# Edge lists loaded first, zero fills issued later and spread, and the last aggregation's rows prepared beside its first columns

## The chip, the cores and the metric

One NeuronCore of a Trainium2 chip runs the whole program. Five engines work side by side: TensorE (PE) multiplies matrices into eight PSUM banks, VectorE (DVE) and ScalarE (ACT) do elementwise work, GpSimd (POOL) here mostly scatters single words into DRAM, and SyncE (SP) issues loads. ACT and POOL issue DMAs too. The metric is the device time of one launch in microseconds.

## The reference, cut to what matters

A graph of N = 3125 nodes with 256 features and E = 53125 directed edges, sorted by destination, goes through two networks, each with a row normalization ahead of it and a residual around it.

```python
h = relu(layernorm(x))
x = x + L0(h, edge_index, edge_weight)       # 3 layers
h = relu(layernorm(x))
x = x + L1(h, edge_index, edge_attr_64)
# L0:  h = h @ W_in + b_in;  per layer:
#      pooled = segment_sum(edge_weight[:, None] * h[col], row) + h
#      hid = relu(batchnorm(pooled @ W1 + b1)); h = relu(batchnorm(hid @ W2 + b2))
# L1:  e = relu(ea @ ee_w1 + ee_b1) @ ee_w2 + ee_b2     (self loops have ea = 0)
#      h = 2 * x + segment_sum(x[src] + e, dst)
#      h = relu(ln(h @ w1 + b1)); h = relu(ln(h @ w2 + b2)); out = relu(ln(x + h @ w3 + b3))
```

## The kernel before

The two aggregations over edges are done as products with dense matrices. `A_d` in DRAM (3200 rows by 3128 columns) holds the summed edge weights plus the identity, `C_d` holds the edge counts. Each is first filled with zeros by DMAs (the diagonal of `A_d` with ones, from `ident`), then POOL writes the nonzero words with 425 indirect DMAs of 125 words each (line 471). Since two edges may have the same place, DVE first sums equal edges: it compares the list of keys `key` with itself at 39 distances (`compare` line 606, `dupD` 618, `totD` 611, `ewD` 624), so that every place is written once. PE turns the tables (line 1307), DVE takes them as `idxA` and `wS`, and POOL starts.

**Start (0 to 201 us).** DVE clears `zt`, the edge tiles and `x_nm`, then SP loads, in this order: the destinations three times in rows of 512 (`dstQ`, `nxtQ`, `farQ`, for a test of the order), `x`, and the overlapping rows of 580 edges `dH`, `sH`, `wH` in 15 pieces, then the weights. ACT issues the 14 DMAs that fill the first 5 of the 25 row blocks of `A_d` as soon as `zt` is clear. DVE works off the order test, the windows (`first`, `relQ`, the bias rows `ee1b`), `key`, the row statistics of `x` (lines 575, 578), the flag, the row scales, and only then the 39 distances. PE waits for the windows (`q_ready`), turns them (line 1273), and then works through the 25 blocks of the input: transpose (1282), product with `W_in` (1290, 1291), ACT copying between them.

**Middle (201 to 1650 us).** POOL scatters into `A_d`, column by column in the order of destinations; a wait on `fl0` to `fl4` keeps it behind the fills of five row blocks. Meanwhile PE, ACT and DVE compute the edge network in 104 groups of 512 edges (`edges`; the sums at line 1352). ACT issues the fill of one block of `A_d` (3 DMAs) after each of the first 20 groups and one block of `C_d` (1 DMA of 1.56 MB) after each of the next 25. Then PE multiplies by `A_d` (line 1455): row block k of the first layer can be loaded once scatter 17 (128 (k + 1) + 120) / 125 has landed. The first layer takes blocks 0 to 19 first, columns 0 to 1535 (the bundle g = 0), then their other columns (g = 1), then blocks 20 to 24. Two more layers follow. The scatters into `C_d` start after those into `A_d`.

**Last aggregation (1650 to 1858 us).** Per row block: PE turns the layer output back (`turn_block`, line 1406, banks 6 and 7), DVE adds it to `x_nm` (841) and takes statistics (847, 850), ACT normalizes (1179), DVE adds a row (864), ACT rounds the high part (1184), DVE subtracts for the low part (868), PE turns the row (`turn_rows`, 1478) and DVE adds it into `S_T` (874). All 25 blocks are done, in fives, before PE begins the product with `C_d` (line 1507): 25 blocks with 12 matmuls each (g = 0, banks 0 to 5), then 25 with 16 each (g = 1, all eight banks). The first g = 1 matmuls wait for DVE to empty the banks (line 919). The means of `w1` are taken out by DVE (908, 899) after the rows. SP loads 4 MB of `w2` (line 417) right behind the last g = 0 block. The last network follows from 1858 us to the end.

```python
for j in range(SC):                    # POOL, scatters into A_d
    if rows and (j == 0 or rows_of_scatter(j) > rows_of_scatter(j - 1)):
        pool.wait_ge(S[f"fl{g}"], 16 * FILLS[g])     # g = (rows_of_scatter(j) - 1) // FG
    if j >= CLS:
        pool.wait_ge(S[f"{name}{j % CLS}"], 16 * (j // CLS))
```

Of the kernel before, what the change touches and what calls it, by code (L numbers as in the profile page):

```python
# [5 lines left out]
F32 = mybir.dt.float32  # L6
# [7 lines left out]
P = 128  # L14
N = 3125
# [44 lines left out]
FG = 5  # L60

# [29 lines left out]
def build(nc, t, out):  # L91
    with ExitStack() as ctx:
# [86 lines left out]
        def early(name, shape, dt=F32):  # L179
# [9 lines left out]
        nxtQ = early("nxtQ", [NGR, GE], I32)  # L189
        farQ = early("farQ", [NGR, GE], I32)  # L190
# [56 lines left out]
        bad = own("bad", [NGR, 4])  # L247
# [27 lines left out]
        names = """consts b1_in first_done q_clear q_in x_in s_in w_in vec_in b_in fl0 fl1 fl2 fl3 fl4 fillC flag_done dd dp pair_in keys_done dup_done turnA tabA turnC tabC g_in idx_done s_init dc tables_out  # L275
# [5 lines left out]
            tr_mm h_ready ln2_st ln2_sd ln2_nb h1_done t1_done hi_done lo_done b_mm b_done c_mm c_ev  # L281
# [30 lines left out]


        @block.sync
        def _(sp):
            sp.wait_ge(S["q_clear"], 7)
            for src, dest, lo in ((t["dst"], dstQ, 0), (t["dst"], nxtQ, 1), (t["dst"], farQ, SEG)):
                sp.dma_start(dest[0:FULLG, :], src[lo:lo + FULLG * GE].rearrange("(g e) -> g e", e=GE)
                             ).then_inc(S["q_in"], 16)
                sp.dma_start(dest[FULLG:NGR, 0:RESTG - lo], src[lo + FULLG * GE:E].rearrange("(a e) -> a e", a=1)  # L320
                             ).then_inc(S["q_in"], 16)
# [15 lines left out]
            sp.dma_start(b_in[:, :], t["L0_gnn_b_in"].rearrange("(a n) -> a n", a=1)).then_inc(S["w_in"], 16)  # L337
# [72 lines left out]
            for n, g, k in stream(L):  # L410
# [16 lines left out]
        def _(pool):  # L427
# [21 lines left out]
            pool.wait_ge(S["pair_in"], 16 * 15)  # L449
# [56 lines left out]
        def _(dve):  # L506
# [31 lines left out]

# [1070 lines left out]
```

## Time and profile before

| | us |
|---|---|
| median of 3 runs | 2431.53 |
| lowest, highest | 2429.82, 2431.66 |
| the profiled execution | 2429.92 |
| its span, first to last instruction | 2428.2 |

The span is 1.7 us shorter than the execution, which lies around it. PE is busy for 2094.2 us of the span (86%), POOL for 1041.4 (43%), DVE for 839.2 (35%), ACT for 579.0 (24%). No engine bounds the whole: the start waits for loads and then DVE, the stretch to about 776 us for POOL, and from there on for PE. Shares of busy time say little here; the places where one engine waits for another say more.

### The profile page before, as it was taken

What the parts mean: (1) busy time and instruction counts of PE and PEld (TensorE: products, weight loads), DVE (VectorE), ACT (ScalarE), POOL (GpSimd) and SP (SyncE); (2) the same over time, 40 slices, a digit from 0 to 9 for tenths busy, and PEclk for the clock granted to TensorE, in tenths of its full rate; (3) what the DMA queues carried; (4) which work ended last, traced back from release to release, by engine and by line L of the source; (5) the groups of instructions that cost most, each with busy time, mean ns of one, the idle gap of its engine ahead of it and who ended that gap; (6) DMA issues with size and microseconds to landing.
All of it is one profiled execution on the core that took longest, in us unless ns stands there. A gap on an engine that the chain in (4) does not pass through costs nothing.

```text
span 2428.2 us, 20128 instructions
## 1 busy us (share of the span) xinstructions
PE 2094.2 (86%) x6940; PEld 1198.6 (49%) x6940; DVE 839.2 (35%) x1599; ACT 579.0 (24%) x1078; POOL 1041.4 (43%) x865
## 2 busy tenths in 40 slices
PE   0495777888995999899998999995998989999995
PEld 0253454555442555344554445543787435456664
DVE  2695454566820002200003000027232134345554
ACT  0133232344200001400005000045101244334442
POOL 0005787888887737777777777200000000000000
PEclk9999998999997999999999999996899999999998
DMA  5205999422352544255551555402693000000000
GB/s 195 61 1 175 337 351 353 119 41 38 95 143 81 149 149 117 50 147 147 155 155 15 144 149 156 151 0 106 203 341 122 0 1 1 9 7 7 7 12 14
DMA packets 110201, 273.36 MB, mean 113 GB/s; under 512 B 47053, under 2 KB 74462, under 8 KB 104723
## 3 DMA queue, kind: packets, MB, share of 16 engines
q1 hardware_dynamic: 68786, 190.54, 24.2%
q10 hardware_dynamic: 14112, 80.08, 8.7%
q0 software_dynamic: 27200, 1.41, 3.4%
q8 instruction: 59, 0.97, 0.2%
q14 instruction: 44, 0.35, 0.0%
HBM read 187.32 MB, written 83.70 MB: 112 GB/s over the span
## 4 chain that ended last, share of the span: by engine, by line
PE 61%; POOL 18%; DVE 9%; issue 6%; SPq 3%; ACT 2%; DMA 1%; DVEq 0%; POOLq 0%
PE bank L1455 29%; POOL A_d L471 18%; PE bank L1540 14%; PE bank L1424 5%; PE bank L1507 5%; PE bank L1528 3%; PE bank L1561 3%; DVE eqD L606 1%; SPq L320 1%; DVE totD L611 1%; DVE ewD L624 1%; DVE dupD L618 1%; PE bank L1406 1%; SPq L332 1%; ACT PT L1135 1%
## 5 line engine op out<-in xcount | busy, mean ns | idle before, releaser
L1455 PE MATMUL bank<-ring,h_nm 128*128 128x512 f32 (+2 forms) x2100 | 805.1, 542 | 32.6 <-DMA ring<-A_d 29.7
L471 POOL DMA_INDIRECT A_d<-wS,idxA x425 | 533.4, 1255 | 325.7 <-DVE wS L648 196.5
L1455 PEld LDWEIGHTS bank<-ring,h_nm 128*128 128x128 f32 x2100 | 396.7, 191 | 406.6 <-issue 200.7
L471 POOL DMA_INDIRECT C_d<-cnt,idxC x425 | 504.4, 1187 | 166.5 <-issue 129.3
L1540 PE MATMUL bank<-za,w 128*128 128x512 f32 (+2 forms) x896 | 341.2, 543 | 12.2 <-ACT za L1221 12.2
L1540 PEld LDWEIGHTS bank<-za,w 128*128 128x128 f32 x896 | 171.2, 192 | 180.3 <-issue 133.5
L1352 PE MATMUL bank<-emb,hot 128*128 128x512 f32 x416 | 126.9, 428 | 30.9 <-issue 24.4
L796 DVE BATCH_NORM_STATS2 bst<-HT 128x6 f32<-128x512 f32 (+2 forms) x42 | 26.3, 626 | 329.0 <-ACT HT L1123 329.0
L1081 ACT ACTIVATE emb<-bank 128x512 fp32r<-128x512 f32 x208 | 113.1, 597 | 112.2 <-PE bank L1338 112.1
L666 DVE SCALAR_TENSOR_TENSOR emb<-bank,emb 128x512 fp32r<-128x512 f32 x208 | 133.3, 682 | 17.2 <-ACT emb L1081 17.2
L1160 ACT COPY PT<-bank 128x512 f32<-128x512 f32 (+2 forms) x28 | 14.9, 532 | 512.3 <-PE bank L1455 512.3
L1507 PE MATMUL bank<-ring,h1hi 128*128 128x398 f32 (+1 forms) x350 | 129.6, 370 | 4.0 <-DMA ring<-C_d 2.6
L1507 PE MATMUL bank<-ring,h1lo 128*128 128x398 f32 (+1 forms) x350 | 129.1, 369 | 0.0
L659 DVE TENSOR_TENSOR hot<-iota,relT 128x512 fp32r<-128x512 f32 x104 | 72.0, 693 | 162.2 <-PE bank L1352 128.2
L1338 PE MATMUL bank<-ee,aT 64*128 64x256 f32 x832 | 125.5, 423 | 0.0
L948 DVE TENSOR_TENSOR acc<-acc,sq 128x512 f32<-128x512 f32 (+2 forms) x84 | 52.4, 624 | 206.3 <-ACT sq L1205 206.3
L1352 PEld LDWEIGHTS bank<-emb,hot 128*128 128x128 f32 x416 | 72.5, 194 | 80.3 <-issue 70.3
L830 DVE COPY h_nm<-bank 128x256 f32<-128x256 f32 (+1 forms) x50 | 21.1, 423 | 235.4 <-PE bank L1406 235.4
L1561 PE MATMUL bank<-w,zb 128*128 128x256 f32 (+1 forms) x400 | 93.0, 393 | 8.9 <-DVE y L966 5.1
L1338 PEld LDWEIGHTS bank<-ee,aT 64*128 64x128 f32 x832 | 75.5, 196 | 45.4 <-issue 39.7
L1325 PE MATMUL bank<-ident,chunk 128*128 128x128 f32 x208 | 42.7, 288 | 59.5 <-DMA chunk<-in_edge_attr 31.6
L1561 PEld LDWEIGHTS bank<-w,zb 128*128 128x128 f32 (+1 forms) x400 | 77.5, 194 | 25.7 <-issue 8.5
(203 smaller groups left out, 1971.1 us busy)
## 6 DMA issues: line engine op xcount, KB each, us to landing
ring<-A_d SPq DMA_DIRECT2D x75, 795.0 KB, 4.4
ring<-A_d SPq DMA_DIRECT2D x75, 768.0 KB, 4.3
C_d<-zt ACTq DMA_DIRECT2D x25, 1564.0 KB, 34.4
ring<-C_d SPq DMA_DIRECT2D x25, 795.0 KB, 4.4
ring<-C_d SPq DMA_DIRECT2D x25, 768.0 KB, 4.3
chunk<-in_edge_attr SPq DMA_DIRECT2D x103, 128.0 KB, 3.0
A_d<-wS,idxA POOLq DMA_INDIRECT x425, 3.7
C_d<-cnt,idxC POOLq DMA_INDIRECT x425, 2.8
```

The source lines that it names most:

```text
L471: pool.indirect_dma_start(dram[:, :], bass.IndirectOffsetOnAxis(ap=idx[:, j:j + 1], axis=0), values[:, j:j + 1], None).then_inc(S[f"{name} ...
L659: dve.tensor_tensor(hot[:, slot, :, :], iota[:, :].unsqueeze(1).to_broadcast([P, GT, P]), relT[:, :, ds(g, 1)].to_broadcast([P, GT, P]), A ...
L666: dve.scalar_tensor_tensor(emb[:, slot, 2 * r:2 * r + 2, 1, :], bank[2 + 2 * slot + r][:, :].rearrange("p (j f) -> p j f", j=2), 0.0, emb[ ...
L1081: act.activation(emb[:, g % 2, 2 * r:2 * r + 2, 0, :], bank[2 + 2 * (g % 2) + r][:, :].rearrange("p (j f) -> p j f", j=2), ACT.Relu).then_ ...
L1338: ins = pe.matmul(pair[h][:, r * D:r * D + D], aT[h * EA:h * EA + EA, g % 2, r, :], ee1[h * EA:h * EA + EA, :], start=False, stop=r == 1)
L1352: ins = pe.matmul(bank[6 + u % 2][:, :], hot[:, g % 2, j, :], emb[:, g % 2, j % 2 * 2 + j // 2, :, :].rearrange("p h f -> p (h f)"), start ...
L1424: ins = pe.matmul(bank[o_ % 8][:, 0:n], w[:, l, kk, m * P:m * P + P], src[:, kk, c0:c0 + n], start=kk == 0, stop=kk == DH - 1)
L1455: ins = pe.matmul(bank[q][:, 0:w], h_nm[:, k, m * P:m * P + P], ring[:, n_ % NSLOT, at:at + w], start=opens, stop=closes)
L1507: ins = pe.matmul(bank[q][:, 0:w], part_[:, k, m * P:m * P + P], ring[:, n_ % NSLOT, at:at + w].bitcast(F32R), start=k == 0 and h == 0, st ...
L1528: ins = pe.matmul(bank[n_ % CB][:, 0:w], w1[:, kk, oc * P:oc * P + P], S_T[:, kk, c0:c0 + w], start=kk == 0, stop=kk == DH - 1)
L1540: ins = pe.matmul(bank[n_ % CB][:, 0:w], w2[:, kk, oc * P:oc * P + P], za[:, kk, 0:w], start=kk == 0, stop=kk == KH - 1)
L1561: ins = pe.matmul(bank[6 + b % 2][0:r, 0:D], zb[p % 2][:, kk, at:at + r], w3[:, kk, :], start=kk == 0, stop=kk == KH - 1)
```

## The change

1. **Loads.** `dH`, `sH` and `wH` are cleared first and loaded first, each in 3 DMAs instead of 5 (one of 105 rows of 580), `sH` and `dstQ` from ACT's queue. `nxtQ` and `farQ` are gone; the order test uses `dH` shifted by 1 and by 40. The wait of PE's input stage is for `W_in` and `b_in` alone.
2. **DVE's order.** `key` comes first, then the 39 distances; the order test, row statistics, row scales, windows and flag are put in before distances 6, 8, 9, 10 and 12 of the loop (dictionary `between`).
3. **Fills.** The first 14 fill DMAs wait until edges and `x` are in. The other blocks of `A_d` are issued after every third group of the edge network, those of `C_d` after every second from group 60 on, the last 3 after the stage.
4. **Last aggregation.** PE turns 9 blocks (all in bank 6), then runs block k of the product with `turn_block(k + 9)` ahead of it and `turn_rows(k + 1)` (bank 7) behind it. DVE takes one block of rows per step, 7 blocks ahead with the sum and statistics. The mean of `mb` is taken out before; the mean of `w1` still after the rows.

```diff
+            sp.wait_ge(S["q_clear"], 1)
+            load_edges(sp, t["dst"], dH)
+            sp.wait_ge(S["q_clear"], 3)
+            load_edges(sp, t["edge_weight"], wH)
+            sp.wait_ge(S["q_clear"], 5)
             sp.dma_start(x_nm[:, 0:NB - 1, :], ...
...
+            between = {6: check_order, 8: row_stats, 9: row_scales, 10: windows, 12: take_flag}
...
             for i, d in enumerate(near):
+                if i in between:
+                    between[i]()
                 if i < last:
                     compare(i + 1)
...
             act.wait_ge(S["s_init"], 1)
+            act.wait_ge(S["pair_in"], 16 * 9)
+            act.wait_ge(S["q_in"], 32)
+            act.wait_ge(S["x_in"], 32)
             for b in range(FG):
                 clear_rows(b)
...
-                    if isinstance(ps_, int) and g + FG < NB:
-                        clear_rows(g + FG)
-                    if isinstance(ps_, int) and NB <= g + FG < 2 * NB:
-                        clear_counts(g + FG - NB)
+                    if isinstance(ps_, int) and g % 3 == 0 and g // 3 + FG < NB:
+                        clear_rows(g // 3 + FG)
+                    if isinstance(ps_, int) and g >= CLEAR_AT and g % 2 == 0:
+                        clear_counts((g - CLEAR_AT) // 2)
...
+            for b in range(AHEAD + 2):
+                turn_block(L, b)
+            turn_rows(0)
+            pe.wait_ge(S["b_cen"], 2)
+            for n_, g, k in stream(L):
+                if g == 0 and k + AHEAD + 2 < NB:
+                    turn_block(L, k + AHEAD + 2)
+                add_counts(n_, g, k)
+                if g == 0 and k + 1 < NB:
+                    turn_rows(k + 1)
```

DVE at the start, before: what stands between the windows and the first distance (`L606` is the comparison).

```order
L565 TENSOR_REDUCE bad<-relQ 104x1
L566 TENSOR_SCALAR bad<-bad 104x1
L569 SCALAR_TENSOR_TENSOR key<-dH,sH 107x580
L575 BN_STATS st<-x_nm 128x6 x25
L578 BN_AGGR mv<-st 128x2 x25
L581 COPY relT<-bank 128x416
L582 COPY dstT<-bank 128x416
L583 CAST blkoff<-bank 1x52
L584 TENSOR_REDUCE bad<-bank 1x1
L585 TENSOR_SCALAR general<-bad 1x1
L588 RECIPROCAL rs<-sd 128x25
L589 SCALAR_TENSOR_TENSOR nb<-mv,rs 128x25
```

DVE at the same work, after: four instructions are one distance (`L616`, `L630`, `L621`, `L636`).

```order
L616 TENSOR_TENSOR eqD<-key 107x540
L630 TENSOR_TENSOR dupD<-dupD,eqD 107x500
L621 TENSOR_TENSOR totD<-totD,ewD 107x500
L636 TENSOR_TENSOR ewD<-eqD,wH 107x500
L578 BN_STATS st<-x_nm 128x6 x25
L581 BN_AGGR mv<-st 128x2 x25
L616 TENSOR_TENSOR eqD<-key 107x540
L630 TENSOR_TENSOR dupD<-dupD,eqD 107x500
L621 TENSOR_TENSOR totD<-totD,ewD 107x500
L636 TENSOR_TENSOR ewD<-eqD,wH 107x500
L585 RECIPROCAL rs<-sd 128x25
L586 SCALAR_TENSOR_TENSOR nb<-mv,rs 128x25
```

The statistics, which stood ahead of the whole loop, now stand inside it, and `key` (not in the piece) stands right ahead of its first comparison.

PE between the last layer and the product with `C_d`, before: all transposes, in fives, then the product.

```order
L1424 MATMUL bank<-HT,W_109 128x396 x4
L1406 MATMUL bank<-ident,PT 128x128 x20
L1478 MATMUL bank<-ident,h1t 128x128 x10
L1406 MATMUL bank<-ident,PT 128x128 x10
L1478 MATMUL bank<-ident,h1t 128x128 x10
L1406 MATMUL bank<-ident,PT 128x128 x10
L1478 MATMUL bank<-ident,h1t 128x128 x10
L1406 MATMUL bank<-ident,PT 128x128 x8
L1406 MATMUL bank<-ident,PT 53x128 x2
L1478 MATMUL bank<-ident,h1t 128x128 x20
L1489 MATMUL bank<-mb,meanm 128x16
L1507 MATMUL bank<-ring,h1hi 128x512
```

PE at the same place, after (`L1433` is `turn_block`, `L1501` is `turn_rows`, `L1518` the product).

```order
L1451 MATMUL bank<-HT,W_107 128x396 x4
L1530 MATMUL bank<-mb,meanm 128x16
L1433 MATMUL bank<-ident,PT 128x128 x18
L1501 MATMUL bank<-ident,h1t 128x128 x2
L1433 MATMUL bank<-ident,PT 128x128 x2
L1518 MATMUL bank<-ring,h1hi 128x512
```

Ten blocks are turned back and one row block is turned ahead of the first matmul of the product, where 25 and 25 were.

DVE at that place, before and then after: `L841` and `L860` are the sum, `L847` and `L863` the statistics.

```order
L841 TENSOR_TENSOR x_nm<-x_nm,bank 128x256 x5
L847 BN_STATS st<-x_nm 128x6 x5
L850 BN_AGGR mv<-st 128x2 x5
L855 RECIPROCAL rs<-sd 128x5
L856 SCALAR_TENSOR_TENSOR nb<-mv,rs 128x5
```

```order
L860 TENSOR_TENSOR x_nm<-x_nm,bank 128x256
L863 BN_STATS st<-x_nm 128x6
L868 BN_AGGR mv<-st 128x2 x5
L882 TENSOR_TENSOR t1t<-h1t,r_eb_132 128x256
L886 TENSOR_TENSOR h1lo<-t1t,h1hi 128x256
L892 SCALAR_TENSOR_TENSOR S_T<-bank,eps_148,S_T 128x2x128
```

One block's sum and statistics now stand in each step beside the three operations of a block seven back, where five blocks of the one and five of the other took turns.

## Rows read from the trace of the kernel before

**Rows 1.** Timeline, 0 to 125 us: start, us, engine, line, operation [idle before <-releaser].
```profile
1.82 2.67 DVE L517 MEMSET zt<- 128x3128 f32 x1 [1.67 <-issue]
...
12.02 0.21 DVE L535 COPY pairs<-ident 104x104 f32<-104x104 f32 x1
...
53.19 0.43 DVE L540 CAST dstF<-dstQ 104x512 f32<-104x512 int32 x1 [40.96 <-DMA farQ<-in_dst]
...
79.17 0.28 DVE L554 CAST ee1b<-b_row 1x256 fp32r<-1x256 f32 x1 [20.33 <-DMA b_row<-in_L_gnn_ee_b]
...
84.17 0.97 PE L1273 MATMUL bank<-ident,relQ 104*128 104x104 f32 x4 [26.05 <-DVE bad L566]
...
84.93 8.26 DVE L575 BATCH_NORM_STATS2 st<-x_nm 128x6 f32<-128x256 f32 x25
...
94.91 0.56 DVE L581 COPY relT<-bank 128x416 f32<-128x416 f32 x1
...
97.04 1.35 DVE L606 TENSOR_TENSOR eqD<-key 107x540 f32<-107x540 f32 x2
...
97.90 1.09 PE L1282 MATMUL bank<-ident,h_nm 128*128 128x128 f32 x4 [11.61 <-ACT h_nm L1045]
```

**Rows 2.** Timeline of PE, 180 to 215 us: end of the input stage, turning of the tables.
```profile
184.13 1.22 PE L1291 MATMUL bank<-b_in,one_row 1*128 1x256 f32 x2
197.15 1.14 PE L1307 MATMUL bank<-ident,tbl 107*125 107x107 f32 x4 [11.80 <-DVE tbl L641]
```

**Rows 3.** POOL's scatters by source line: duration ns min/median/max, first and last start.
```profile
L471 POOL DMA_INDIRECT A_d<-wS,idxA x425: 1182/1187/1705, 201.3 to 862.8; - x142
```

**Rows 4.** The same line by windows: width, POOL busy (xcount), PE clock, DMA share, GB/s.
```profile
250.00:300.00 50.00, 39.94 (x34) 0.93 1.00 335
...
500.00:550.00 50.00, 40.55 (x32) 1.00 0.23 41
```

**Rows 5.** Timeline of POOL, 640 to 670 us.
```profile
641.61 1.59 POOL L471 DMA_INDIRECT A_d<-wS,idxA  x1 [0.31 <-issue]
```

**Rows 6.** The edge sums (line 1352, 4 to a group) by windows: width, PE busy (xcount).
```profile
250.00:300.00 50.00, 12.30 (x41) 0.93 1.00 335
...
450.00:500.00 50.00, 16.53 (x57) 1.00 0.22 39
```

**Rows 7.** Timeline of PE, 600 to 800 us: product with `A_d`, blocks up to 19.
```profile
650.82 92.97 PE L1455 MATMUL bank<-ring,h_nm 128*128 128x512 f32 x216 [1.16 <-ACT S_T L1116]
...
781.11 8.24 PE L1455 MATMUL bank<-ring,h_nm 128*128 128x512 f32 x12 [18.46 <-DMA ring<-A_d]
```

**Rows 8.** Timeline, 1640 to 1720 us: rows of the last aggregation.
```profile
1651.60 9.21 ACT L1135 ACTIVATE PT<-PT,bbi,bsc 128x512 f32<-128x512 f32 x14 [0.82 <-DVE bbi L805]
...
1663.17 0.66 PE L1406 MATMUL bank<-ident,PT 128*128 128x128 f32 x2 [0.18 <-DVE x_nm L841]
...
1663.87 0.42 DVE L841 TENSOR_TENSOR x_nm<-x_nm,bank 128x256 f32<-128x256 f32 x1 [0.42 <-PE bank L1406]
...
1667.93 0.42 DVE L864 TENSOR_TENSOR t1t<-h1t,r_eb 128x256 f32<-128x256 f32 x1
...
1668.99 0.41 DVE L864 TENSOR_TENSOR t1t<-h1t,r_eb 128x256 f32<-128x256 f32 x1
```

**Rows 9.** Timeline of PE, 1690 to 1870 us: first matmul of each bundle of the product.
```profile
1710.68 0.77 PE L1507 MATMUL bank<-ring,h1hi 128*128 128x512 f32 x1 [1.44 <-DVE S_T L874]
...
1785.32 0.45 PE L1507 MATMUL bank<-ring,h1hi 128*128 128x398 f32 x1 [2.57 <-DMA ring<-C_d]
```

**Rows 10.** The product (line 1507) by windows: width, PE busy (xcount), granted clock, DMA share.
```profile
1708.00:1715.10 7.10, 4.42 (x11) 0.50 0.00 0
```

**Rows 11.** Timeline of DVE, 1705 to 1725 us: the mean of `w1`.
```profile
1710.37 2.28 DVE L908 TENSOR_REDUCE w1s<-w 128x2 f32<-128x2048 f32 x1
...
1712.89 1.42 DVE L899 TENSOR_SCALAR w<-w,w1s 128x1024 f32<-128x1024 f32 x2
```

**Rows 12.** Timeline of SP's queue, 1640 to 1870 us.
```profile
1769.20 4.18 SPq L417 DMA_DIRECT2D w<-in_L_gnn_w  x8
```

More of the change, by code:

```diff
@@ L60 @@
 FG = 5
+AHEAD = 7
+CLEAR_AT = 60
 def last_scatter(k):
@@ L589, in _, with check_order @@
-            dve.scalar_tensor_tensor(nb[:, :], mv[:, :, 0], -1.0, rs[:, :], ALU.mult, ALU.mult).then_inc(S["ln_nb"], 1)
+            def check_order():
+                here = dH[:, SEG:SEG + RE]
+                c(dve.tensor_tensor(later[:, :], here, dH[:, SEG + 1:SEG + 1 + RE], ALU.is_gt))
+                c(dve.tensor_reduce(bad[0:NR, 0:1], later[:, :], AX.X, ALU.add))
+                c(dve.tensor_tensor(later[:, :], here, dH[:, 2 * SEG:2 * SEG + RE], ALU.is_equal))
+                c(dve.tensor_reduce(bad[0:NR, 1:2], later[:, :], AX.X, ALU.add))
+                dve.wait_ge(S["q_in"], 32)
+                c(dve.tensor_copy(dstF[:, :], dstQ[:, :]))
+                dve.sem_inc(S["q_ready"], 1)
@@ new lines, in windows @@
+            def windows():
+                dve.wait_ge(S["first_done"], 1)
+                c(dve.tensor_scalar(first[:, :], bank[3][0:NGR, 0:1], float(WIN), None, ALU.min))
+                c(dve.tensor_scalar(relQ[:, :], dstF[:, :], first[:, 0:1], None, ALU.subtract))
+                dve.wait_ge(S["b1_in"], 16)
+                c(dve.tensor_copy(ee1b[0:1, 0:D], b1_row[:, :]))
+                c(dve.tensor_copy(ee1b[0:1, D:2 * D], b1_row[:, :]))
+                for h in range(2):
+                    c(dve.tensor_tensor(ee1b[32:33, h * D:h * D + D], b1_row[:, :], ee1b[0:1, h * D:h * D + D].bitcast(F32),
+                                        ALU.subtract))
+                dve.wait_ge(S["consts"], 9)
+                c(dve.scalar_tensor_tensor(tmpQ[:, :], dstF[:, :], float(SHARE), eQ[:, :], ALU.mult, ALU.subtract))
+                c(dve.tensor_reduce(bad[0:NGR, 3:4], tmpQ[:, :], AX.X, ALU.max))
+                c(dve.tensor_reduce(place[:, :], tmpQ[:, :], AX.X, ALU.min))
+                c(dve.scalar_tensor_tensor(bad[0:NGR, 3:4], place[:, :], -1.0, bad[0:NGR, 3:4], ALU.mult, ALU.max))
+                c(dve.tensor_scalar(bad[0:NGR, 3:4], bad[0:NGR, 3:4], float(SHARE * NEAR), None, ALU.is_gt))
+                c(dve.tensor_reduce(bad[0:NGR, 2:3], relQ[:, :], AX.X, ALU.max))
+                dve.tensor_scalar(bad[0:NGR, 2:3], bad[0:NGR, 2:3], float(P - 1), None, ALU.is_gt
+                                  ).then_inc(S["q_ready"], 1)
@@ L833, in _ @@
             c(dve.tensor_scalar(eps2[:, :], epsv[:, :], 2.0, None, ALU.add))
+            dve.wait_ge(S["b_sum"], 1)
+            c(dve.tensor_reduce(mbs[:, :], bank[2][:, 0:2 * KH].rearrange("p (a b) -> p a b", a=2), AX.X, ALU.add))
+            for i in range(2):
+                dve.tensor_scalar(mb[:, i, :], mb[:, i, :], mbs[:, i:i + 1], None, ALU.subtract
+                                  ).then_inc(S["b_cen"], 1)
             dve.wait_ge(S["e2_ev"], OUTS)
```

235 lines of the change are left out of this document (99 added, 136 removed).

## The prediction

> **What bounds the kernel now.** I read the chain of waits first: the start is DVE and SP's queue, then POOL's line 471 up to some 776 us, then PE without a break except at 1651 to 1710 us. So there are three places to look at.
>
> *Start* [rows 1, 2]. DVE is through its clearing at 12.2 us and then waits 40.96 us for `farQ` and 20.33 us for the bias row. The first comparison starts at 97.04. PE's input stage runs from 97.90 to 185.35 and then PE sits idle for 11.80 us until the tables are ready at 197.15. DVE sets the start of the scatters (201.3 [rows 3]); PE's stage is 12 us shorter than that.
>
> *Middle* [rows 3, 7]. From 201.3 to 862.8 POOL issues 425 scatters, (862.8 - 201.3) / 424 = 1.56 us each. PE waits 18.46 us for block 19 of the product, which needs scatter 17 (2560 + 120) / 125 = 364, and starts it at 781.11. It had started the product at 650.82 and done 18 blocks in 92.97 us (5.2 each), so it had much time left. What moves the scatters earlier moves all behind them earlier.
>
> *Last aggregation* [rows 8, 9]. ACT begins the last normalization at 1651.60, the product starts at 1710.68 and waits for DVE's line 874. In these 59 us PE only transposes.
>
> **The start, part by part.** DVE's clearing loses `nxtQ` and `farQ` (about 0.5 each, an estimate from the 2.67 us that `zt` takes for six times the columns) and ends at some 11.5 us. The edge rows are issued from 2.4 us on with nothing ahead of them; I take them as landed by then. `key` lies between 84.1 and 84.93 [rows 1], 0.8 us, so the first comparison starts at 12.5. From there to the tables DVE needs 197.1 - 97.04 = 100.1 us [rows 1, 2], of which 39 distances take about 2.4 each. Put in between: order test, four operations of 500 columns at 0.7 (from `eqD`, 1.35 for two) and a cast of 0.43, 3.3; row statistics, 94.91 - 84.93 = 10.0; scales and flag, 97.04 - 94.91 = 2.1; windows, 84.17 - 79.17 = 5.0 and `first` and `relQ`, 0.7. Sum 21.1, tables at 12.5 + 100.1 + 21.1 = 133.7.
>
> But PE's input stage stands behind the windows in PE's order, and these come after 10 distances: 14.4 + 3.3 + 4.8 + 10.0 + 2.4 + 0.5 + 2.4 + 5.7 = 43.5 after the first comparison. PE's small transposes add 2.1, so the stage starts at 12.5 + 45.6 = 58.1, takes the same 87.5 (its chain with ACT is untouched), and with ACT's last copy (0.9 with the semaphores, an estimate) the tables are turned at 146.5. **PE takes DVE's place as the bound, 13 us later than DVE's tables.** The start comes forward by 197.15 - 146.5 = 50.6 us. `W_in`, the bias row and `x` have 20 us and more in hand at those points, the 8 MB of first fills some 80; `dstQ` about 10.
>
> **The scatters.** A scatter costs 1.19 us and 0.30 of issue, 1.49 [rows 3, 5], if nothing disturbs it; at 641 us, beside DVE's two-input operations, it is 1.59. In 250 to 300 us, where fills take every DMA engine, some 33 scatters fit, in 500 to 550 some 31 [rows 4]: 0.02 and 0.12 us above the floor. The edge groups pass at 41 / 4 = 10 and 57 / 4 = 14 in 50 us [rows 6]. So a group costs POOL 0.06 us in the starved pace and 0.26 in the free one. With the fills spread, nearly all 104 groups run at the free pace, and the half that didn't costs 52 x 0.2 = 10 us more; none if the delay follows DVE's work alone. I take 7, bounds 0 and 11. The faster edge stage gives nothing: PE had time left. The waits on fills don't bind: blocks 5 to 9 are wanted by scatter 70, at about 150 + 70 x 1.56 = 259 us, and are issued by group 12, at some 200; blocks 20 to 24 by scatter 331, at 660, issued by group 57, at 355. `C_d`'s last zeros leave at some 530, wanted at 730. Net for start and middle: 50.6 - 7 = 43.6.
>
> On these delays the Trainium skill, SBUF — State Buffer, section "SBUF: two separate sides", says that a DVE operation with two SBUF inputs and a GpSimd operation that reads SBUF exclude each other, the later one waiting for the whole of the other. By that rule a scatter could take 1.19 + 0.69 us; the longest here is 1.705 [rows 3], so this trace shows delays, but none that long. It speaks against the change, since DVE becomes denser beside POOL; the slower rival below is this case, worked out from rows.
>
> **The last aggregation.** With one bank, a block goes transpose, 0.70 us, sum 0.42, 0.15 back to PE, 1.27 in all [rows 8]. Seven blocks from 1653.2 and the first group's statistics end at 1662.6, with scales 1663.0; ACT is free since 1660.8 and not late. Two more sums with statistics, `t1t`, rounding and `h1lo` are some 3.2: the product starts at **1666.2** instead of 1710.68. It starts with the granted clock at 0.50 (1.2 GHz) for its first matmuls, as now [rows 10]. The 300 matmuls took 1785.32 - 2.57 - 1710.68 = 72.1 us [rows 9]. Between them come 16 + 24 pairs of transposes. A pair takes 0.66 at the low clock [rows 8], so at most 26 us for all, and at least 6 if half hidden in the matmul before; I take 0.25 a pair, 10 us, since at the full clock it is half and overlaps. End of the bundle: 1666.2 + 82.1 = 1748.3. DVE per step: 1.06 for the three operations of a block [rows 8], 0.8 for sum and statistics, 0.2 for the fives, 2.1 against PE's 3.1 to 3.3: hidden, and nothing in the order makes PE wait for DVE's current step.
>
> What is late next is the change of bundle. The mean of `w1`, 1712.89 + 1.42 - 1710.37 = 3.9 us [rows 11], was hidden under the product and now stands between the last row and emptying the banks. The last row ends 0.9 into block 24 (2.8 long), so DVE is free 2.0 after the bundle's end; six evictions at 0.6 (an estimate: the 0.42 of 256 columns grown to 512) let the first g = 1 block end 6.9 after it. Before, the wait for the ring was 2.57 and the block 2.9: 1788.2. The 4 MB of `w2` no longer show: the next ring load landed 16.1 us after their issue [rows 9, 12], and five blocks now last 15.3. So 1748.3 + 6.9 = 1755.2, a gain of **33.0**, bounds 20 (transposes at 0.66 with a late start) and 37.
>
> **Sum.** 43.6 + 33.0 = 76.6 us off the profiled execution of 2429.92: 2353.3. The median is 1.6 above that execution, and the runs spread over 1.8; I take half of it: **2354 us**.
>
> **Rivals.**
> 1. *The edge rows land late*, at 20 to 30 us instead of 12, since `x` and three lists share the DMA engines. For: the first 60 us now show loads that DVE waits for 61 us in all. Against: those stood behind 8 MB of fills and in a longer queue. 2362 to 2372.
> 2. *PE waits for DVE in each step of the last product.* Then DVE's 1.06 comes on top: 25 x 1.06 = 27, 2381. Against: sums run 7 blocks ahead.
> 3. *The input stage runs at the full clock*, as PE's later matmuls do, and DVE's tables at 133.7 bind: 12.8 less, 2341. Against: its pace was even over all 87 us.
> 4. *The spread doesn't spread:* groups go at the starved pace, 50 / 10.25 = 4.9 us. The second edge map has 56 matmuls, 24 us at the product's 92.97 / 216 = 0.43 [rows 7]. So the product would start at 155 + 104 x 4.9 + 24 = 689 us and reach block 19 at 689 + 18 x 5.2 = 782 instead of 737: 45 us lost, 2399. Against: each fill has half to a third as many bytes per group.
> 5. *Slower than before: DVE's denser work holds up every scatter.* If all 364 look like the 1.59 of [rows 5], they take 364 x 1.89 = 688 us instead of 568 + 7, and the time is 2354 + 113 = 2467. It decides from 77 / 364 = 0.21 above 1.58, a mean of 1.79 per scatter. Against: at 500 to 550 us, with DVE at the free pace, the mean is 1.61.
>
> **How the numbers follow.** Forecast 0.64, rival 1 0.12, rival 2 0.07, rival 3 0.06, rival 4 0.04, rival 5 0.03; 0.04 is left for what I don't see, half of it near no change. The range takes in the forecast with its bounds (scatters 0 to 11, last part 20 to 37), and rivals 1 and 3: 2338 to 2380, which leaves out 0.18. A measurement of this kernel tells 0.2%, about 5 us, from no change. Faster 0.94, same 0.02, slower 0.04.
>
> **What would show it.** Right: the first comparison at 12 to 13 us, DVE's tables near 134, PE's turning of them near 146 with no wait for DVE; first scatter near 150; block 19 with a wait for the ring near 737; product with `C_d` 15 us after the last normalization's start, 3.1 to 3.3 us a block, and PE waiting some 3 us for line 919's successor ahead of g = 1. Wrong: DVE waiting for edge rows beyond 15 us; PE idle ahead of the tables; scatters above 1.65 us in the mean; gaps between blocks of the last product.

## Result: 2353.2 us, and the profile after

| | before | after |
|---|---|---|
| median of 4 runs (lowest to highest), us | 2430.7 (2429.8 to 2431.7) | 2353.2 (2351.0 to 2354.3) |
| profiled run: span / its own time, us | 2428.2 / 2429.9 | 2352.2 / 2354.0 |

The ratio is 0.968, with a 95% interval of 0.9663 to 0.9697: 77 us faster. The forecast was 2354.

The start of the changed kernel, from its timelines (start us, length us, engine, line, operation, and in brackets the idle time before it and what ended that), against [rows 1 to 3]:

```profile
12.24 1.35 DVE L616 TENSOR_TENSOR eqD<-key 107x540 f32<-107x540 f32 x2
...
57.88 1.12 PE L1306 MATMUL bank<-ident,h_nm 128*128 128x128 f32 x4
...
132.64 0.68 DVE L653 TENSOR_TENSOR tbl<-tbl,key 107x500 f32<-107x500 f32 x1
...
145.81 1.17 PE L1331 MATMUL bank<-ident,tbl 107*125 107x107 f32 x4 [0.46 <-ACT h_nm L1079]
...
147.93 0.90 DVE L657 CAST idxA<-bank 125x424 int32<-125x424 f32 x1 [14.01 <-PE bank L1331]
...
149.95 1.36 POOL L471 DMA_INDIRECT A_d<-wS,idxA  x1 [145.16 <-DVE wS L660]
```

Look at the brackets. Before, PE waited 11.80 us for DVE's table; now PE goes from its input stage (57.9 to 145.3) straight to the tables, and it is DVE that waits, 14.01 us for PE. The bound has changed sides, and the first scatter goes at 150.0 where it went at 201.3.

PE's product with `A_d`, against [rows 7]:

```profile
547.26 77.52 PE L1482 MATMUL bank<-ring,h_nm 128*128 128x512 f32 x180 [1.16 <-ACT S_T L1139]
...
711.01 8.49 PE L1482 MATMUL bank<-ring,h_nm 128*128 128x512 f32 x12 [18.45 <-DMA ring<-A_d]
737.06 7.42 PE L1482 MATMUL bank<-ring,h_nm 128*128 128x512 f32 x12 [17.56 <-DMA ring<-A_d]
```

The product starts 104 us earlier, at 547, and that is worth nothing: PE waits 7.52 us for block 15 and 17.6 to 19.4 us for each of the four after it, which the scatters must fill first. Block 19 starts at 737.06, not 781.11, so 44.05 us are gained here. POOL's scatters have their own pace, by windows of line 471 (width, busy and count, PE's granted clock, share of the DMA engines, GB/s):

```profile
150.00:250.00 100.00, 81.10 (x63) 0.98 0.60 182
...
650.00:750.00 100.00, 79.50 (x67) 0.65 0.28 74
```

The last aggregation, against [rows 8, 9, 11]:

```profile
1609.62 2.93 ACT L1158 ACTIVATE PT<-PT,bbi,bsc 128x512 f32<-128x512 f32 x4 [0.82 <-DVE bbi L817]
...
1623.59 0.77 PE L1518 MATMUL bank<-ring,h1hi 128*128 128x512 f32 x1 [0.46 <-DVE h1lo L886]
...
1701.98 2.28 DVE L921 TENSOR_REDUCE w1s<-w 128x2 f32<-128x2048 f32 x1
...
1705.82 3.67 DVE L932 TENSOR_TENSOR S_T<-S_T,bank 128x512 f32<-128x512 f32 x6
1706.65 0.42 PE L1518 MATMUL bank<-ring,h1hi 128*128 128x398 f32 x1 [2.31 <-DVE S_T L932]
...
1783.03 1.52 PE L1553 MATMUL bank<-S_T,w 128*128 128x512 f32 x3 [1.56 <-DVE S_T L932]
```

The product with `C_d` starts 14.0 us behind the last normalization; it was 59.1. Before, the last network started here:

```profile
1860.02 2.38 PE L1528 MATMUL bank<-S_T,w 128*128 128x512 f32 x5 [1.56 <-DVE S_T L919]
```

From the last normalization (42.0 us earlier than before) to the last network (1783.03 for 1860.02, 77.0 earlier) the part got 35.0 us shorter.

### The profile page after: what moved, and what is told of

It is laid out like the page before. It is cut to its first block, busy times and chain, and to the rows that moved or that the text cites. A ratio compares the mean times of both kernels' runs of the same rounds, so it can differ in the third digit from the quotient of the medians.

```text
span 2352.2 us, 20120 instructions
## 1 busy us (share of the span) xinstructions
PE 2078.6 (88%) x6940; PEld 1195.9 (51%) x6940; DVE 839.8 (36%) x1596; ACT 580.5 (25%) x1078; POOL 1048.6 (45%) x865
## 4 chain that ended last, share of the span: by engine, by line
PE 68%; POOL 20%; issue 5%; DVE 5%; ACT 1%; DMA 1%; DVEq 0%; SPq 0%; POOLq 0%; ACTq 0%
PE bank L1482 30%; POOL A_d L471 20%; PE bank L1565 15%; PE bank L1518 6%; PE bank L1451 6%; PE bank L1553 4%; PE bank L1586 3%; PE bank L1314 2%; PE bank L1315 1%; PE bank L1433 1%; PE bank L1306 1%; PE bank L1576 0%; DVE rstd L969 0%; ACT PT L1158 0%; DMA A_d<-wS,idxA 0%
## 5 line engine op out<-in xcount | busy, mean ns | idle before, releaser
L1482 PE MATMUL bank<-ring,h_nm 128*128 128x512 f32 (+2 forms) x2100 | 813.5, 546 | 84.3 <-DMA ring<-A_d 81.4
L471 POOL DMA_INDIRECT A_d<-wS,idxA x425 | 540.8, 1273 | 274.4 <-DVE wS L660 145.2
L1518 PE MATMUL bank<-ring,h1hi 128*128 128x398 f32 (+1 forms) x350 | 132.8, 379 | 2.8 <-DVE S_T L932 2.3
L678 DVE SCALAR_TENSOR_TENSOR emb<-bank,emb 128x512 fp32r<-128x512 f32 x208 | 133.3, 682 | 2.4 <-ACT emb L1100 2.4
L1518 PE MATMUL bank<-ring,h1lo 128*128 128x398 f32 (+1 forms) x350 | 130.0, 371 | 0.0
L1363 PE MATMUL bank<-ee,aT 64*128 64x256 f32 x832 | 120.2, 408 | 0.0
```

Of the source, the lines that this page charges most:

```text
L471: pool.indirect_dma_start(dram[:, :], bass.IndirectOffsetOnAxis(ap=idx[:, j:j + 1], axis=0), values[:, j:j + 1], None).then_inc(S[f"{name} ...
L678: dve.scalar_tensor_tensor(emb[:, slot, 2 * r:2 * r + 2, 1, :], bank[2 + 2 * slot + r][:, :].rearrange("p (j f) -> p j f", j=2), 0.0, emb[ ...
L1363: ins = pe.matmul(pair[h][:, r * D:r * D + D], aT[h * EA:h * EA + EA, g % 2, r, :], ee1[h * EA:h * EA + EA, :], start=False, stop=r == 1)
L1482: ins = pe.matmul(bank[q][:, 0:w], h_nm[:, k, m * P:m * P + P], ring[:, n_ % NSLOT, at:at + w], start=opens, stop=closes)
L1518: ins = pe.matmul(bank[q][:, 0:w], part_[:, k, m * P:m * P + P], ring[:, n_ % NSLOT, at:at + w].bitcast(F32R), start=k == 0 and h == 0, st ...
```

## Experiments

All twelve kernels start from the changed kernel, except one. Times are medians; each is beside runs of the kernel before on the same chip, at 2429.9 to 2431.6.

**The two parts apart.** `start_only` has the new loads, DVE order and fills with the old last aggregation:

> The change without its last part: the loads, the order of DVE's start and the spread fills as in the changed kernel, the last aggregation as before. Theory (the two parts are independent and sit one behind the other on the path): the last aggregation's old part costs what it gave, 35.0 us by the two traces (77.0 of shift at the last network less 42.0 at the last normalization), so 2353.2 + 35.0 = 2388 us, 42 under the kernel before. The scatters start at 150.0 as in the changed kernel. Rival (the parts help each other, since the new last part also moves the loads of the counts or the clock): more than 5 us away from 2388.

`last_only` is the kernel before with the new last aggregation:

> The kernel before with the new last aggregation alone. Theory of two independent parts: 2430.7 - 35.0 = 2396 us (a range of 3 for the granted clock); the product with C_d starts 14 us after the last normalization and its first half takes 80.6 us. My prediction on record had 33.0 for this part, which gives 2398. Rival (the parts interact): more than 5 us away from 2396.

Measured: 2390.3 (ratio 0.9815, 0.9783 to 0.9848) and 2395.1 (0.9851, 0.9835 to 0.9868). Taken one at a time the parts give 40 and 35 us, 75 together against 77: they add, as they sit one behind the other on the path.

**What bounds the new start.** `dve_plus` makes DVE later:

```
+            for i in range(12):
+                c(dve.tensor_tensor(later[:, :], dupD[:, :], dupP[:, :], ALU.add))
```

> The changed kernel with 12 more additions of 500 columns on DVE in front of the tables' last steps (the result is written over and changes nothing). Each takes 0.59 to 0.70 us with its semaphore, 7 to 8.4 us in all, so DVE's tables are ready at some 141 us and not at 133.3. Theory (PE's input stage, which ends at 145.4, bounds the start): no change within 0.2%, first scatter still at 150.0, and DVE's wait for PE ahead of the index table shrinks from 14.0 to about 6 us. Rival (DVE's tables bound the start): 7 to 8.4 us slower, 2361, first scatter at 158.

Measured: 2351.3 (0.9671, 0.9655 to 0.9688), no change. Its timelines:

```profile
141.19 0.68 DVE L655 TENSOR_TENSOR tbl<-tbl,key 107x500 f32<-107x500 f32 x1
...
145.79 1.17 PE L1333 MATMUL bank<-ident,tbl 107*125 107x107 f32 x4 [0.46 <-ACT h_nm L1081]
...
147.91 0.90 DVE L659 CAST idxA<-bank 125x424 int32<-125x424 f32 x1 [5.46 <-PE bank L1333]
149.93 1.36 POOL L471 DMA_INDIRECT A_d<-wS,idxA  x1 [145.13 <-DVE wS L662]
```

The table is 8.55 us later, DVE's wait for PE shrinks by 8.55 (14.01 to 5.46), and the first scatter stays where it was. `turn_mid` moves PE's turning of the tables into its input stage instead:

```
             for b in range(NB + 1):
+                if b == 22:
+                    pe.wait_ge(S["flag_done"], 1)
+                    pe.wait_ge(S["dup_done"], 1)
+                    turn_tables(4, tbl, totD, "turnA")
                 if b < NB:
                     turn_input(b)
```

> The changed kernel with PE's turning of the tables put inside its input stage, ahead of block 22 (134 us by 57.9 + 22 x 3.47), and not behind it. Theory (PE's input stage bounds the start): the tables are turned at 134.3 to 136.5, the first scatter goes at 138.4 (the 4.15 us from turning to scatter stay), 11.5 us earlier than 150.0, the wait of block 19 of the product comes 11 us earlier (726), and the time is 2353.2 - 11.5 = 2341.7 us. Rival 1 (DVE's tables bound it): no gain, 2353. Rival 2 (the 2 us that PE's stage and so the edge stage end later count more than the scatters): 2 us slower.

Measured: 2339.2 (0.9628, 0.9611 to 0.9644), 14.0 us under the changed kernel.

```profile
133.44 1.15 PE L1322 MATMUL bank<-ident,tbl 107*125 107x107 f32 x4 [1.69 <-DVE tbl L653]
...
137.58 1.36 POOL L471 DMA_INDIRECT A_d<-wS,idxA  x1 [132.78 <-DVE wS L660]
...
724.15 8.02 PE L1482 MATMUL bank<-ring,h_nm 128*128 128x512 f32 x12 [18.59 <-DMA ring<-A_d]
```

The first scatter is 12.4 us earlier and block 19 is 12.9 (the time has 1.1 more; in the traces the second maps of the three layers, 56 matmuls each, take 68.9 us in sum for 70.0): PE's input stage was the bound, and the start's gain goes through to the scatters one to one.

**What a scatter waits for.** `hot_single` builds the edge stage's selection matrices from operations with one SBUF input:

```
-                    dve.tensor_tensor(hot[:, slot, :, :], iota[:, :].unsqueeze(1).to_broadcast([P, GT, P]),
-                                      relT[:, :, ds(g, 1)].to_broadcast([P, GT, P]), ALU.is_equal
-                                      ).then_inc(S["e_hot"], 1)
+                    for j in range(GT):
+                        ins = dve.tensor_scalar(hot[:, slot, j, :], iota[:, :], relT[:, j, ds(g, 1)], None,
+                                                ALU.is_equal)
+                    ins.then_inc(S["e_hot"], 1)
```

> The changed kernel with the selection matrices of the edge stage (512 columns for each of 104 groups, one DVE operation with two SBUF inputs, 0.69 us) made by four operations of 128 columns with one SBUF input and a value per row. In the changed kernel 223 scatters went in the 360 us from 160 to 520, 1.614 us each, and 1.49 each from 650 to 750, where DVE does nothing; at 400 us every scatter of 1.50 to 1.55 us ran beside such an operation and those between took 1.19. Theory (a scatter waits for the rest of a DVE operation with two SBUF inputs, and for little else): the mean falls to between 1.49 and 1.53, so block 19 of the product comes 19 to 28 us earlier (709 to 718) and the time is 2325 to 2334 us; DVE's groups take about the same. Rival 1 (the delay comes from DMA traffic or from DVE being busy at all): 1.61 as before and 2353. Rival 2 (operations with one input hold the scatters as well, for their own time): half the gain, some 2342.

`hot_double` issues the old operation twice per group:

> The changed kernel with each selection matrix computed twice by the same operation with two SBUF inputs. Theory (a scatter waits for the rest of such an operation): the edge stage's delay, (1.614 - 1.49) x 223 = 28 us over its groups or 0.27 a group, doubles; scatters there 1.70 to 1.75 us each, block 19 some 25 to 30 us later, time 2378 to 2384. The edge stage itself gets longer by 0.3 to 0.6 us a group, which is not on the path (PE then reaches block 18 by 640 + 60 = 700 us). Rival (DVE's work is not what delays scatters): 2353, scatters at 1.61.

Measured: `hot_single` 2324.0 (0.9537, 0.9511 to 0.9563), 29 us faster, at the fast edge of what was expected, with block 19 at 709.48. `hot_double` 2354.2 (0.9683, 0.9669 to 0.9698): no change at all, where the theory had 25 to 30 us of loss. So the kind of operation matters as expected, and the arithmetic was wrong. The timelines of DVE and POOL in the changed kernel, around 400 us:

```profile
399.70 0.69 DVE L671 TENSOR_TENSOR hot<-iota,relT 128x512 fp32r<-128x512 f32 x1 [1.12 <-PE bank L1377]
...
402.99 0.69 DVE L671 TENSOR_TENSOR hot<-iota,relT 128x512 fp32r<-128x512 f32 x1 [0.80 <-PE bank L1377]
...
399.90 1.55 POOL L471 DMA_INDIRECT A_d<-wS,idxA  x1 [0.30 <-issue]
401.75 1.18 POOL L471 DMA_INDIRECT A_d<-wS,idxA  x1 [0.30 <-issue]
403.24 1.50 POOL L471 DMA_INDIRECT A_d<-wS,idxA  x1 [0.30 <-issue]
```

and in `hot_double`:

```profile
403.46 0.69 DVE L671 TENSOR_TENSOR hot<-iota,relT 128x512 fp32r<-128x512 f32 x1 [1.68 <-PE bank L1381]
404.18 0.69 DVE L675 TENSOR_TENSOR hot<-iota,relT 128x512 fp32r<-128x512 f32 x1
...
403.01 1.18 POOL L471 DMA_INDIRECT A_d<-wS,idxA  x1 [0.30 <-issue]
404.49 1.44 POOL L471 DMA_INDIRECT A_d<-wS,idxA  x1 [0.31 <-issue]
```

A scatter is held only if it *starts* inside such an operation, and then until just before its end: 399.90 starts 0.49 before the end and is 0.36 longer, 403.24 starts 0.44 before it and is 0.31 longer; 403.01 was under way when the operation began at 403.46 and took its usual 1.18. Counted over all rows from 160 to 740 us, 90 of the 96 scatters that start inside line 671 in the changed kernel are longer, by 27.9 us in sum (the other six start in its last 0.15 us); of the 106 that start beside `emb`, `gsum` or the sum into `S_T`, which read a PSUM bank, none is, and of the 132 that start beside nothing, none. The last 31 start beside the operations for `C_d`'s table, nearly all with two SBUF inputs (`eqC`, `cnts`), and 20 of them are held, for 8.0 us. This loss of 8 us stands in every kernel here, and no run takes it out.

In `hot_single` 65 scatters start inside the one-input operations; 14 are longer, by at most 0.09 us each and 0.7 us in sum. But these operations are not free of the scatters: now DVE waits. One that begins 0.5 to 0.9 us after a scatter's start ends with the scatter, at most 0.1 us behind it, and not after its own 0.28; one that begins in the scatter's first 0.49 us is not held. That happens to 102 of the 416, for 27.8 us in sum (duration in ns, minimum, median and maximum):

```profile
L672 DVE TENSOR_SCALAR hot<-iota,relT x416: 266/283/701, 155.9 to 547.4; 128x128 fp32r<-128x128 f32 x139
```

A group takes 3.8 us for 3.5, and that is not on the path. So the wait was moved to the engine that had time left, and hardly made smaller.

The Trainium skill, SBUF — State Buffer, section "SBUF: two separate sides", says that a DVE operation with two SBUF inputs and a GpSimd operation that reads SBUF lock each other out, whichever starts first holding the ports to its end. The trace agrees for DVE first: the scatter waits for the rest. For the scatter first it does not show it: 27 of the 104 operations of line 671 start while a scatter is under way, and all 104 took the same time:

```profile
L671 DVE TENSOR_TENSOR hot<-iota,relT x104: 691/693/695, 155.9 to 518.0; 128x512 fp32r<-128x512 f32 x104
```

How many scatters are held is then a matter of **phase**. In the changed kernel a group takes 3.3 us around 400 us, which is two scatters of 1.49 and one delay of 0.35. Each delay puts the second next scatter into the next group's operation: 96 of 104 operations have a scatter starting inside. Starts that fell anywhere would hit a 0.69 us window once in 1.49 us, 46%: `hot_double`, at 4.3 us a group, has 98 of 208 operations hit, 47%, and its 94 held scatters lose 28.6 us, hardly more than the 27.9 of the changed kernel. That phase is the reason is read from these counts; no run shifts it by itself.

`fills_packed` issues the zeros as before the change, a block in each of the first 45 groups:

> The changed kernel with the zeros issued as in the kernel before: a block of A_d in each of the first 20 edge groups, then a block of C_d in each of the next 25. The 71 MB need some 203 us at 350 GB/s, from 155 to 360, in which a group takes 4.9 us and a scatter, as in the kernel before (124 in the 190 us from 210 to 400), 1.53. Theory of my prediction (the free pace costs scatters, 0.13 against 0.27 us a group): 41 groups x 0.14 = 6 us less of delay, block 19 at 731 and 2347 us; the product starts at some 600 and has done its 18 blocks by 693, still in time. Rival 1 (only the number of DVE's operations counts, not their pace): 2353. Rival 2 (the spread is what lets PE be in time): slower, with PE the bound, over 2358.

Measured: 2344.0 (0.9628, 0.9602 to 0.9654), 9.2 us *faster* than the changed kernel.

```profile
601.64 92.97 PE L1479 MATMUL bank<-ring,h_nm 128*128 128x512 f32 x216 [1.16 <-ACT S_T L1136]
...
727.34 7.29 PE L1479 MATMUL bank<-ring,h_nm 128*128 128x512 f32 x12 [17.68 <-DMA ring<-A_d]
```

The product starts 54 us later and block 19 still 9.7 earlier, with 17.68 us of wait in hand. Here 61 scatters are held for 18.1 us in the edge stage: 9.8 us less, which is the whole difference. The spreading of the zeros costs 9 us and gives nothing.

`fills_at_once` takes the fills' wait for the early loads out:

```
             act.wait_ge(S["s_init"], 1)
-            act.wait_ge(S["pair_in"], 16 * 9)
-            act.wait_ge(S["q_in"], 32)
-            act.wait_ge(S["x_in"], 32)
```

> The changed kernel without the fills' wait for the edge rows, dstQ and x: the 8 MB go from some 9 us on. Theory (loads beside fills get a part of the DMA engines, and only x, wanted at 34.9, and W_in and the bias row, wanted at 50 to 58, are near enough to matter): x lands at some 9 + 11 MB / 0.35 = 40 us, DVE waits 5 us for it, PE's input stage starts 5 us later and the time is 2358; bounds 2353 (x is not late) and 2365 (the edge rows too, which are still on their way at 9 us). Rival (the wait is useless because the loads went out first): 2353.

Measured: 2362.3 (0.9715, 0.97 to 0.973), 9 us slower, with this row in its timeline, twice what I had put down:

```profile
46.45 8.26 DVE L578 BATCH_NORM_STATS2 st<-x_nm 128x6 f32<-128x256 f32 x25 [11.47 <-DMA x_nm<-in_x]
```

So zeros behind the loads are worth 9 us, and it is `x` that they protect; the edge rows were in time either way, with the first comparison at 12.24 in both.

**The change of bundle.** `w1_early` takes the mean of `w1` during steps 20 to 22 of the product:

> The changed kernel with the mean of w1 (3.9 us of DVE between the last row and the emptying of the banks) taken during steps 20 to 22 of the last product, where DVE has some 1.8 us to spare in each. Theory: the evictions start as soon as the bundle's last matmul is done (1704.3 and not 1705.8 in the profiled run of the changed kernel), so PE goes on 1.4 us earlier; the time alone can hardly show it (2351.8), the trace can: PE's wait ahead of the second half falls from 2.31 us to about 0.9. Rival (the mean sat on the path with its whole 3.9 us): 2349. Rival 2 (DVE's 2.28 us in step 20 makes PE wait for a row there): no gain.

Measured: 2348.7 (0.9657, 0.9637 to 0.9677). The trace tells more than the time. From the last aggregation's first transposes to the last network it is 170.0 us (1611.22 to 1781.2) against 171.8. PE's wait ahead of g = 1 is shorter, but ends in something new:

```profile
1690.51 0.47 PE L1517 MATMUL bank<-ring,h1hi 128*128 128x512 f32 x1 [0.84 <-DVE h1lo L886]
...
1706.54 0.45 PE L1517 MATMUL bank<-ring,h1hi 128*128 128x398 f32 x1 [0.96 <-DMA ring<-C_d]
```

Behind DVE stood the ring: the wait falls from 2.31 to 0.96 us and no further. And rival 2 came true as well: DVE's 2.28 us in step 20 make PE wait 0.84 us for a row, and g = 0 takes 1.2 us longer (82.0 for 80.8). So g = 1 starts at 1706.54, where it started at 1706.65, and nearly the whole gain is the clock. In the changed kernel the matmuls behind the 2.31 us of idleness run at the lower level, 12 in 3.4 us, and in `w1_early`, behind 0.96 us, they do not: the 16 matmuls of the first block end 1.8 us earlier. The windows of the changed kernel just behind the wait (PE, PE's weight loads, DVE, ACT, POOL, granted clock, DMA share, GB/s):

```profile
1707.00:1710.40 3.40, 3.40 (x12) 3.11 (x11) 3.40 (x6) 0.00 (x0) 0.00 (x0) 0.52 1.03 420
1711.00:1714.40 3.40, 3.40 (x20) 3.40 (x19) 3.40 (x4) 0.00 (x0) 0.00 (x0) 1.00 1.00 372
```

and of `w1_early`:

```profile
1706.50:1710.00 3.50, 3.46 (x19) 3.46 (x20) 3.50 (x4) 0.00 (x0) 0.00 (x0) 1.00 1.02 414
```

`ahead5` shortens the lead of the sums over the product (`AHEAD = 5`):

> The changed kernel with the sums of the last aggregation running 5 blocks ahead of the product and not 7. My argument against a wait in each step was that lead. Theory: the lead only has to cover the scales of the next group of five, which come from the sum of block b + 5 in step b; with 5 the statistics of a group are complete in the step just ahead of its first block, some 3 us before PE wants it, and DVE and ACT need about 0.35 (aggregates) + 0.3 + 0.5 (scales) + 0.6 + 0.43 + 0.37 + 0.42 for that block: PE waits 0 to 2 us at each of four group changes, and the product starts 2 blocks (2.5 us) earlier, since two sums less stand ahead of it: 2350 to 2358. Rival (a lead of 7 is needed throughout): 25 steps x 1 us, 2375.

Measured: 2345.1 (0.9642, 0.9617 to 0.9667), but two of its four runs are at 2339.0 and two at 2351.2 and 2351.7, so the median is no time of either kind (see the last section). The profiled run is one of the longer two, and there the part from the first transposes (1608.77) to the last network (1780.6) takes 171.8 us, the same as with a lead of 7, and PE waits for a row once in the product, 0.31 us. A lead of 5 is enough.

**Put together.** `mid_hot` has `turn_mid`, `hot_single` and `w1_early` in one kernel:

> The changed kernel with three things together: tables turned inside PE's input stage (turn_mid, 14.0 us by itself), selection matrices by operations with one SBUF input (hot_single, 29.2 us by itself), and the mean of w1 in the product. Theory (both shift the start and the pace of the same chain of scatters, so they add until PE is the bound): block 19 at 737.1 - 12.9 - 27.6 = 696.6; PE alone would reach it at 578.4 + 98.1 = 676.5, so it still waits; 2353.2 - 14.0 - 29.2 - 1.4 = 2308.6 us. Rival (PE becomes the bound): no wait for the ring at block 19, and more than 2313.

Measured: **2309.5 (ratio 0.9503, 0.949 to 0.9516)**, 5 runs from 2309.2 to 2311.9, and 43.7 us under the changed kernel. `best17` goes one step on and puts a third of DVE's row statistics behind the tables:

> mid_hot with DVE's row statistics split: 17 blocks of x ahead of the tables, 8 behind them, PE turning the tables ahead of its block 16, and the fills of blocks 5 to 14 of A_d issued during the input stage instead of the edge stage. Theory: DVE's tables are ready 8 x 0.4 = 3.2 us earlier (130.1), the first scatter goes at 134.4 and block 19 at 693.4, while PE's stage, which now waits for the tables and the last 8 rows, ends 80.9 - 3.47 x 17 = 22 us later and reaches block 19 by 698 at the latest: the two are near a tie, 2305 us where the scatters bind. Rival 1 (PE binds): 2309 to 2315. Rival 2 (fills issued earlier delay ACT's copies or the loads of x's neighbours): over 2315.

Measured: 2313.6 (0.9521, 0.9508 to 0.9534), which is rival 1. The first scatter goes at 134.39, 3.2 us earlier than in `mid_hot`, as worked out, but the product of `best17` runs without a wait for the ring:

```profile
605.54 103.27 PE L1493 MATMUL bank<-ring,h_nm 128*128 128x512 f32 x240 [1.16 <-ACT S_T L1150]
```

where `mid_hot` has

```profile
583.56 98.12 PE L1482 MATMUL bank<-ring,h_nm 128*128 128x512 f32 x228 [1.16 <-ACT S_T L1139]
697.77 7.71 PE L1482 MATMUL bank<-ring,h_nm 128*128 128x512 f32 x12 [16.09 <-DMA ring<-A_d]
```

PE is the bound in `best17`. Its input stage had stood still for 22.54 us until the tables were there and for 8.86 us more until the last rows were; of these, 2.5 were ACT still issuing zeros (its square root, ready to go at 137.3, ran at 139.86). Each row of statistics that DVE puts off brings the scatters 0.4 us forward and, at the pace of this profile, holds PE for 3.5, and `mid_hot` has 16.09 in hand: little is left to be had that way.

## Why the prediction was right

Its steps, in its own order:

- *First comparison* at 12.5: 12.24. *Start of PE's input stage* at 58.1: 57.88. *DVE's tables* at 133.7: 133.3 (132.64 and 0.68 long). *Turned* at 146.5: 145.81. *Gain of the start* 50.6: 201.3 - 150.0 = 51.3. That PE takes DVE's place as the bound was the step that decided, and `dve_plus` and `turn_mid` show it from both sides. It holds at the pace that the stage has in the profiled runs; the last section shows a second one.
- *The scatters' delay*, 7 with bounds 0 and 11: from the first scatter to block 19 it was 781.1 - 201.3 = 579.8 us and is 737.1 - 150.0 = 587.1, so 7.3. The size was right and its reason only in part. I put 0.2 us more on each group that passes at the free pace, taken from windows. It is not the pace itself: it is how many scatters start inside a two-input operation, and at the free pace of this kernel nearly every group holds one. Up to the scatter that block 19 needs, line 471 took 572.0 us before and 579.4 now, 7.4 more; the selection matrices held 66 of these scatters for 20.8 us before and 92 for 28.3 now, 7.5 more. From the same reason I expected 6 us from `fills_packed` (9.2 measured) and, wrongly, 25 to 30 from `hot_double` (none).
- *Net at block 19* 43.6: 44.05. At the last normalization 42.0 of it are left. The 2.1 us were lost in between in the products and layers that the change does not touch; of these 0.96 and 0.48 are in two maps of 56 matmuls. The first by windows of the changed kernel and of the kernel before:

```profile
1258.00:1286.40 28.40, 23.90 (x56) 11.53 (x56) 9.75 (x20) 17.98 (x30) 22.61 (x20) 0.91 0.08 1
```

```profile
1301.50:1329.00 27.50, 22.94 (x56) 11.13 (x56) 9.65 (x20) 17.93 (x30) 22.02 (x19) 0.94 0.08 1
```

  The same 56 matmuls take PE 0.96 us longer at a granted clock of 0.91 for 0.94. The last network and what follows took 1.0 us more. The prediction had no term for either.
- *Product 14.6 behind the last normalization*: 14.0. *Bundle* 82.1: 80.8 (1623.59 to 1704.34); the pairs of transposes cost some 0.2 and not 0.25. *First block of g = 1 done 6.9 after it*: 7.0, with a wait of 2.31 for DVE where I had about 3, and a clock at the lower level behind it, which I did not have. *Sum* 33.0: 35.0. I wrote that the 4 MB of `w2` no longer show; by my own numbers they came 0.8 us late (16.1 against 15.3), and in `w1_early` PE waits for the ring behind them.
- The sum was 76.6 and the span got 76.0 shorter. 44.05 - 2.1 + 35.0 - 1.0 gives it: two terms a little too low, and two small losses that were not in it.

The rivals. The edge rows were not late (1); the 61 us of waits named there end at 79 us and not at 60. PE waits for DVE in no step of the last product (2); `ahead5` shows that the lead was even longer than needed. The spread does spread (4), groups pass in 3.5 us, but it should not have been made: `fills_packed` is 9 us faster. DVE's denser work does hold up scatters (5), with a mean of 1.59 up to the scatter that block 19 needs, and not 1.79. Rival 3, an input stage at the full clock, is a real case: the last section shows it.

## What to carry to other kernels

When the engine that waits and the engine that is waited for change places, look for the point in the new bound's own order where the late input can be taken up: eight transposes moved 3 blocks forward gave 14 us here. Before making a stage faster or smoother, ask who waits for it: the edge stage and the start of the product came 104 us earlier for nothing, and the smoothing itself cost 9 us. Where GpSimd issues a long row of scatters on the path, look at DVE's operations with two SBUF inputs beside it first. Operations with one SBUF input moved the wait to DVE here, which had time left; where DVE is the bound they may not pay. Read the delay scatter by scatter against DVE's rows, since a mean over a window hides that the delay depends on phase.

## What I had not expected of the hardware

- A scatter of 1.19 us is held by a DVE operation with two SBUF inputs only if it starts inside it, for the rest of it less 0.13 us; doubling these operations changed nothing, since, by the counts, two periodic loops had locked in phase (96 of 104 hit) and the doubled one had not (98 of 208). With one SBUF input it was DVE's operation that waited for the scatter, up to 0.42 us longer than its 0.28.
- PE's input stage has two paces, and the windows of the granted clock don't tell them apart. In the changed kernel it takes 3.47 us a block, as in all profiles here but one. In `mid_hot`'s it takes 1.86 us a block, the first 22 are done at 98.8, and PE waits 34.65 us for DVE's tables. The windows from 60 us on read 1.00 in both; first the changed kernel:

```profile
60.00:100.00 40.00, 40.00 (x93) 22.77 (x92) 39.86 (x69) 12.44 (x33) 0.00 (x0) 1.00 0.05 15
...
L1314 PE MATMUL bank<-W_in,hT x100: 634/634/796, 59.1 to 143.6; 128*128 128x256 f32 x100
```

  then `mid_hot`:

```profile
60.00:98.00 38.00, 38.00 (x163) 23.25 (x162) 37.86 (x66) 22.50 (x60) 0.00 (x0) 1.00 0.05 16
101.00:130.00 29.00, 0.00 (x0) 0.00 (x0) 28.83 (x48) 0.00 (x0) 0.00 (x0) 0.51 0.00 0
135.00:149.00 14.00, 13.83 (x33) 7.84 (x31) 1.71 (x4) 2.36 (x7) 9.25 (x8) 0.50 0.07 3
...
L1314 PE MATMUL bank<-W_in,hT x100: 379/379/796, 59.1 to 147.1; 128*128 128x256 f32 x100
...
133.47 1.14 PE L1322 MATMUL bank<-ident,tbl 107*125 107x107 f32 x4 [34.65 <-DVE tbl L653]
...
135.67 1.91 PE L1314 MATMUL bank<-W_in,hT 128*128 128x256 f32 x4
...
139.14 1.91 PE L1314 MATMUL bank<-W_in,hT 128*128 128x256 f32 x4
```

  The trace of the changed kernel holds no record of the clock before 160.9 us, and a window without one reads 1.00. That of `mid_hot` has its first record at 60.7 us, with 1.00, and there the pace doubles; 0.50 stands from 101.7 us, when PE sits idle, to 163.1, and behind the tables a block takes 3.47 us (135.67 to 139.14). So 3.47 us is the pace at the lower of the two levels, 1.2 GHz, and the profiled run of the changed kernel did its whole input stage there. Why the clock rose at 60.7 us in one run alone is not shown.
- At the full clock rival 3 holds: PE is through long before DVE's tables, and these bound the start. In `mid_hot`, which turns the tables inside the stage, that changes nothing (first scatter at 137.61, and at 137.58 in `turn_mid` at the slow pace). In the changed kernel the tables could be turned at 133.4 and not at 145.8, 12.4 us earlier, an estimate from these rows. It fits the times: in the kernels that turn the tables behind the input stage, 7 of 39 runs were 8 to 15 us shorter than the others of the same kernel (2312.0 beside 2324.8, 2339.0 beside 2351.2, 2376.3 beside 2390.1); in the three that turn them inside it, none of 14, and none of the 4 of `last_only`, which has the old start. No profiled run was one of the seven, so for them it is argued and not shown.
